# Graph attention over edges: the rests and low parts of a super in one VectorE operation each, and a new order of a step on three engines

## The chip, the cores and the metric

The kernel runs on one core of a Trainium2 chip. The metric is the device time of one execution in microseconds (us). The time before is the median of three runs, 2892.13 us (2888.07 to 2903.88).

## The reference

Four layers run in sequence on 3125 nodes with 256 features and 50000 edges: a graph convolution, a top-1 mixture of experts, a graph attention of four heads with 64 channels each, and a top-2 mixture of experts. The change lies in the graph attention. For every edge its core is this:

```python
e = x_l[src] + x_r[dst] + (ea @ W_e).reshape(-1, H, C)
e = jnp.where(e > 0, e, NEG_SLOPE * e)
logits = jnp.einsum('ehc,hc->eh', e, att)
m = jax.ops.segment_max(logits, dst, num_segments=N)
a = jnp.exp(logits - m[dst])
denom = jax.ops.segment_sum(a, dst, num_segments=N)
alpha = a / denom[dst]
out = jax.ops.segment_sum(x_l[src] * alpha[..., None], dst, num_segments=N)
```

## The kernel before

The edges are sorted by the bucket of 128 nodes in which their destination lies, and padded. A *super* is 256 edges of one bucket, in two halves of 128 (`SUB = 2`), with an edge on each of the 128 partitions. There are 220 supers. The kernel goes over them once, with a running maximum for every node (`g_mrun`) and running sums for every node (`g_acc`, 4 heads of 64 channels and one sum of exponentials). When the maximum of a bucket grows, its sums are scaled down by `l_cexp` first.

The work on a super is spread over six steps of a software pipeline. In step s, the stages 0 to 5 work on the supers s, s-1, ..., s-5. The code writes out all 225 steps, without a loop, and for each engine the function `step` says in which order the stages stand within a step. Nothing but this order and the semaphores decides when something runs; each engine takes its instructions in the order written. The stages, with the lines of the kernel before:

- Stage 0: VectorE makes the one-hot matrix `l_hot` of the destinations (L2024). TensorE transposes it and the edge attributes `l_stk` into one PSUM bank (L1980, L1982).
- Stage 1: ScalarE copies both to SBUF and makes the penalty `l_pen` from the one-hot matrix (L1882 to L1884). TensorE makes `l_ps_z`, the sum e of the reference (L1959 to L1963). ScalarE applies the ReLU (`l_rz`, L1916).
- Stage 2: TensorE makes the logits from `l_rz` (L1929, L1930). VectorE adds a linear part (`l_ls`, L2018). TensorE transposes the logits of each head along the free axis (`l_ps_lb`, eight transposes, L1972).
- Stage 3: VectorE finds the maximum of each node and head over the super (four operations of L2010, each with an accumulator read), the new running maximum `l_mnew` (L2031), and splits this into bf16 parts (`l_mrest` L2040, `l_mlow` L2050). TensorE brings the maximum back to the edges with six small matmuls (L1991, into columns of the bank `l_ps_ag`; called the maxima here). ScalarE makes `l_cexp` (L1911).
- Stage 4: VectorE makes `l_arg`, logit minus maximum (L2014), and cuts it off at 0 (L2021). ScalarE makes the exponential (L1900) and scales the rows of the second half by it (L1904); VectorE scales those of the first half (`l_val`, L2034). VectorE then splits the f32 values into bf16 parts: the upper 16 bits are read in place, `l_rest` is what is left (L2059, one operation for each half), and `l_low` what is left of that (L2066, one for each half).
- Stage 5: ScalarE scales the running sums by `l_cexp` (L1894, four operations). TensorE sums the values over the edges with the one-hot matrix (L1942, L1945, into `l_ps_ag`). VectorE adds this to `g_acc` (L2047).

`l_ps_lb` exists once, so the transposes of one super wait until the four maxima operations have read the one before. `l_ps_z` and `l_ps_ag` exist twice. SyncE loads the records of the edges and GpSimd gathers the rows of `x_l` up to ten supers ahead (L1851, L1866).

```python
dve.wait_ge(S["lb"], r3 + 1)
dve.wait_ge(S["hot_c"], 2 * r3 + 2)
dve.nop(nofuse=True)
```

Of the kernel before, what the change touches and what calls it, by code (L numbers as in the profile page):

```python
# [27 lines left out]
P = 128  # L28
# [9 lines left out]
SUB = 2  # L38
# [72 lines left out]
def live(s, lag, n):  # L111

    return 0 <= s - lag < n if isinstance(s, int) else True
# [1658 lines left out]
def attend(nc, K, A):  # L1772
# [8 lines left out]
    with ExitStack() as c:  # L1781
# [90 lines left out]
        def _(act):  # L1872
            act.preload_act_table(ACT.Exp)
            act.wait_ge(S["pb"], 1)

            def step(s, u, i, ctx):
                if live(s, 1, SUPERS):
                    r, v = s - 1, (u - 1) % U
                    act.wait_ge(S["stk_ps"], r + 1)
                    wait(act, S["md"], r - 3)  # L1880
                    wait(act, S["tm"], 4 * (r - 4))
                    act.activation(hot_b[:, v, :], ps_hot, ACT.Copy).then_inc(S["hot_c"], 1)  # L1882
                    act.activation(stk[:, v, :], ps_stk, ACT.Copy).then_inc(S["stk_c"], 1)
                    act.activation(pen[:, v, :], ps_hot, ACT.Identity, scale=FAR, bias=pen_b[:, :]  # L1884
                                   ).then_inc(S["hot_c"], 1)
                if live(s, 5, SUPERS):
                    r, v = s - 5, (u - 5) % U
                    accb = A["acc"][:, bass.ds(ctx[s - 5], 1), :].rearrange("p o c -> p (o c)")
                    act.wait_ge(S["c"], r + 1)
                    wait(act, S["acc"], r)  # L1890
                    act.nop(nofuse=True)
                    for h in range(HEADS):
                        head = accb[:, h * (HC + 1):(h + 1) * (HC + 1)]
                        ins = act.activation(head, head, ACT.Copy, scale=cexp[:, v, h:h + 1])  # L1894
                    ins.then_inc(S["sc"], 1)
                if live(s, 4, SUPERS):
                    r, v = s - 4, (u - 4) % U
                    act.wait_ge(S["arg"], r + 1)
                    wait(act, S["ag"], r - 1)
                    act.activation(val[:, v % 2, :, :, HC], arg[:, v, :, :], ACT.Exp).then_inc(S["a"], 1)  # L1900
                    act.wait_ge(S["a"], r + 1)
                    last = SUB - 1
                    for h in range(HEADS):
                        ins = act.activation(val[:, v % 2, last, h, 0:HC], rows[:, v, last, h * HC:(h + 1) * HC],  # L1904
                                             ACT.Copy, scale=val[:, v % 2, last, h, HC:HC + 1])
                    ins.then_inc(S["val1"], 1)
                if live(s, 3, SUPERS):
                    r, v = s - 3, (u - 3) % U
                    act.wait_ge(S["dm"], r + 1)
                    wait(act, S["sc"], r - 2)  # L1910
                    act.activation(cexp[:, v, :], dm[:, v, :], ACT.Exp).then_inc(S["c"], 1)  # L1911
                if live(s, 1, SUPERS):
                    r, v = s - 1, (u - 1) % U
                    wait(act, S["lg"], r - 1)
                    act.wait_ge(S["z"], r + 1)
                    act.activation(rz[:, v % 2, :, :], ps_z[v % 2][:, :, :], ACT.Relu).then_inc(S["rz"], 1)  # L1916
            run_straight(SUPERS, U, LAST, step, buckets(ENG.Activation))

        @block.tensor
        def _(pe):  # L1920
            def step(s, u, i, ctx):
# [10 lines left out]
                if live(s, 5, SUPERS):  # L1932
                    r, v = s - 5, (u - 5) % U
                    ag = ps_ag[v % 2]
                    pe.wait_ge(S["low"], SUB * r + SUB)
                    wait(pe, S["acc"], r - 1)
# [12 lines left out]
                if live(s, 1, SUPERS):  # L1949
# [6 lines left out]
                    for k in range(2):  # L1956
# [5 lines left out]
                        for piece in range(3):  # L1962
                            mm = pe.matmul(z, A["xr_p"][:, bass.ds(b, 1), piece, cols].rearrange("p o d -> p (o d)"),  # L1963
                                           hot_b[:, v, :], start=False, stop=(piece == 2))
                    mm.then_inc(S["z"], 1)
                if live(s, 2, SUPERS):
                    r, v = s - 2, (u - 2) % U
# [7 lines left out]
                if live(s, 0, SUPERS):  # L1975
# [8 lines left out]
                    mm.then_inc(S["stk_ps"], 1)  # L1984
                if live(s, 3, SUPERS):
                    r, v = s - 3, (u - 3) % U
                    pe.wait_ge(S["ml"], r + 1)
                    wait(pe, S["acc"], r - 1)
                    for j in range(SUB):
                        for n, part in enumerate((mlow[:, v, :], uppers(mrest[:, v, :]), uppers(mnew[:, v, :]))):  # L1990
                            mm = pe.matmul(ps_md[v % 2][:, j, :], hot_b[:, v, j * P:(j + 1) * P], part,  # L1991
                                           start=(n == 0), stop=(n == 2))
                    mm.then_inc(S["md"], 1)
            run_straight(SUPERS, U, LAST, step, buckets(ENG.PE))

        @block.vector
        def _(dve):
            def step(s, u, i, ctx):
# [3 lines left out]
                on3, on4, on5 = live(s, 3, SUPERS), live(s, 4, SUPERS), live(s, 5, SUPERS)  # L2002
                b3, b5 = early(dve, ctx[s - 3]) if on3 else None, early(dve, ctx[s - 5]) if on5 else None
                if on3:
                    m = A["mrun"][:, bass.ds(b3, 1), :].rearrange("p o h -> p (o h)")
# [3 lines left out]
                    for h in range(HEADS):  # L2009
                        dve.tensor_tensor_reduce(junk[:, h, :], ps_lb[:, h, :], pen[:, v3, :], 1.0, -3.0e38,  # L2010
                                                 ALU.add, ALU.max, tmax[:, v3, h:h + 1]).then_inc(S["tm"], 1)
                if on4:
                    dve.wait_ge(S["md"], r4 + 1)
                    dve.tensor_tensor(arg[:, v4, :, :], ls[:, v4, :, :], ps_md[v4 % 2], ALU.subtract).then_inc(S["sub"], 1)  # L2014
# [4 lines left out]
                if on4:  # L2019
                    dve.wait_ge(S["sub"], r4 + 1)  # L2020
                    dve.tensor_scalar(arg[:, v4, :, :], arg[:, v4, :, :], 0.0, None, ALU.min).then_inc(S["arg"], 1)  # L2021
                if live(s, 0, SUPERS):
# [29 lines left out]
                if on4:  # L2052
                    whole = [val[:, v4 % 2, j, :, :].rearrange("p h c -> p (h c)") for j in range(SUB)]
                    some = [rest[:, v4 % 2, j, :] for j in range(SUB)]
                    dve.wait_ge(S["val"], r4 + 1)
                    for j in range(SUB):
                        if j == SUB - 1:
                            dve.wait_ge(S["val1"], r4 + 1)
                        dve.tensor_tensor(some[j], whole[j], uppers(whole[j]), ALU.subtract).then_inc(S["rest"], 1)  # L2059
                if on3:  # L2060
                    dve.wait_ge(S["dm"], r3 + 1)
                    dve.tensor_scalar(m, mnew[:, v3, :], 1.0, None, ALU.mult).then_inc(S["mst"], 1)
                if on4:
                    for j in range(SUB):
                        dve.wait_ge(S["rest"], SUB * r4 + j + 1)
                        dve.tensor_tensor(low[:, v4 % 2, j, :], some[j], uppers(some[j]), ALU.subtract  # L2066
                                          ).then_inc(S["low"], 1)
            run_straight(SUPERS, U, LAST, step, buckets(ENG.DVE))

# [646 lines left out]
```

## Time and profile before

| | |
|---|---|
| median of 3 runs (range) | 2892.13 us (2888.07 to 2903.88) |
| the profiled execution's own time | 2878.0 us |
| its span | 2876.2 us |
| mean granted TensorE clock over the span | 0.841 |
| busy: TensorE matmuls / VectorE / ScalarE / GpSimd | 78% / 72% / 42% / 53% |
| the attention's loop, first to last `l_mlow` | 1452.0 to 2425.6 us |
| loop, 1500 to 1600 us: TensorE / VectorE / ScalarE / GpSimd busy | 99.97 / 100.00 / 85.97 / 47.17 us of 100 |

The profile is one execution. A row of a timeline gives the start and the length of an instruction, or of several alike merged into one row. VectorE's instructions overlap at their ends: the next one starts before the one in front has ended, so the cost of an instruction to VectorE is the distance from its start to the next start, and not its length. For the same reason a busy share of 100% does not say that no instruction waited.

### The profile page before, as it was taken

Reading aid. Unit: us, or ns where it says so; the run is one execution under the profiler, and the core shown is the slowest. Engines: PE = TensorE matmul, PEld = TensorE weight load, DVE = VectorE, ACT = ScalarE, POOL = GpSimd, SP = SyncE. Lnnn points to the kernel's source line nnn. Section 1 sums busy time; section 2 is a strip of 40 time slices with the busy share of each in tenths; the row PEclk is TensorE's granted clock in tenths of the full one; section 3 lists DMA queues with packets and bytes.
Section 4 is the critical chain, followed back from the end, with each engine's and each line's share of the span. In section 5 each row is a group of like instructions: output and inputs, shape, how many; then the busy total and the mean of one; then the engine's idle time right before and its main releaser. Section 6 shows DMA issues by size and latency. Waiting matters only on the chain. (4 is left out here: it accounts for less than half of the span.)

```text
span 2876.2 us, 58548 instructions
## 1 busy us (share of the span) xinstructions
PE 2246.0 (78%) x15327; PEld 1721.9 (60%) x15327; DVE 2061.8 (72%) x8090; ACT 1213.6 (42%) x4032; POOL 1529.3 (53%) x1526
## 2 busy tenths in 40 slices
PE   5885576777753999427099999999999998348994
PEld 4783234433321566214089999999999997236663
DVE  8785778766656211368089999999999998675455
ACT  1772100000001222214078888888888887821110
POOL 0335877777777777767654444444444441004441
PEclk9886778855656999759599999999999999568997
DMA  5402343543361343224033333333323333252224
GB/s 174 144 27 57 82 104 101 152 100 101 99 101 63 113 143 109 64 59 142 23 90 73 74 74 75 75 75 73 73 73 75 75 73 75 89 206 61 65 63 152
DMA packets 261544, 262.10 MB, mean 91 GB/s; under 512 B 145699, under 2 KB 214141, under 8 KB 260850
## 3 DMA queue, kind: packets, MB, share of 16 engines
q0 software_dynamic: 63808, 147.58, 19.7%
q1 hardware_dynamic: 189378, 103.29, 13.0%
q10 hardware_dynamic: 8048, 7.57, 0.8%
q8 instruction: 137, 2.24, 0.3%
q14 instruction: 173, 1.42, 0.2%
HBM read 196.23 MB, written 62.07 MB: 90 GB/s over the span
## 5 line engine op out<-in xcount | busy, mean ns | idle before, releaser
L1866 POOL DMA_INDIRECT l_rows<-xl_tab,l_ra x440 | 462.9, 1052 | 498.0 <-DMA l_ra<-rec_a 408.3
L984 PE MATMUL c_ps<-room_a 128*128 128x256 f32 x864 | 397.4, 572 | 178.4 <-DVE room_a L1119 97.2
L963 POOL DMA_INDIRECT room_a<-h_tab,c_rec x432 | 451.6, 1045 | 134.5 <-issue 95.7
L866 POOL DMA_INDIRECT rec_a<-room_a x390 | 380.3, 975 | 119.2 <-issue 117.4
L984 PEld LDWEIGHTS c_ps<-room_a 128*128 128x128 f32 x864 | 190.4, 263 | 380.8 <-DVE room_a L1119 267.3
L2010 DVE CUSTOM_DVE_ANT_0 l_junk<-l_ps_lb,l_pen 128x256 bf16<-128x256 f32 x880 | 319.3, 419 | 5.9 <-PE l_ps_lb L1972 4.3
L1126 DVE TENSOR_TENSOR x_sb<-x_sb,c_ps 128x256 f32 x432 | 181.8, 421 | 149.5 <-PE c_ps L984 135.6
L1929 PE MATMUL l_bank_l<-g_att_d,l_rz 128*128 128x4 f32 x1760 | 238.3, 256 | 4.6 <-ACT l_rz L1916 1.8
L1904 ACT ACTIVATE l_val<-l_rows,l_val 128x64 f32<-128x64 f32 x880 | 234.2, 337 | 7.1
L1894 ACT ACTIVATE g_acc<-g_acc,l_cexp x880 | 234.0, 345 | 1.1 <-issue 0.9
L1929 PEld LDWEIGHTS l_bank_l<-g_att_d,l_rz 128*128 128x128 f32 x1760 | 219.3, 191 | 21.5 <-ACT l_rz L1916 6.6
L1269 ACT ACT_TABLE_LOAD x1 | 1.3, 1283 | 541.6 <-PEq L897 541.6
L1972 PE MATMUL l_ps_lb<-ident,l_ls 128*128 128x128 f32 x1760 | 228.3, 273 | 0.5 <-DVE l_ls L2018 0.5
L1963 PE MATMUL l_ps_z<-l_hot_b,g_xr_p 128*128 128x256 bf16 x1320 | 217.5, 273 | 0.0
L1972 PEld LDWEIGHTS l_ps_lb<-ident,l_ls 128*128 128x128 f32 x1760 | 198.3, 137 | 3.5 <-DVE l_ls L2018 0.6
L1959 PE MATMUL l_ps_z<-ident,l_rows 128*128 128x128 f32 x880 | 176.6, 283 | 4.3 <-DMA l_rows<-xl_tab,l_ra 4.3
L1119 DVE TENSOR_SCALAR room_a<-iota_f,c_rec 128x128 f32<-128x128 f32 x432 | 156.2, 362 | 19.5 <-DMA c_rec<-rec_c 14.1
L2059 DVE TENSOR_TENSOR l_rest<-l_val 128x260 f32<-128x260 f32 x440 | 167.7, 422 | 0.0
L2066 DVE TENSOR_TENSOR l_low<-l_rest 128x260 bf16<-128x260 f32 x440 | 167.6, 422 | 0.0
L540 POOL DMA_INDIRECT rec_c<-p_recs,room_a x52 | 59.3, 1140 | 174.0 <-DVE p_recs L797 162.1
L873 DVE CAST room_a<-src_f 128x5 int32<-128x5 f32 x78 | 14.9, 190 | 187.8 <-DMA rec_a<-room_a 187.8
L2024 DVE TENSOR_TENSOR l_hot<-iota_f,l_ra 128x256 bf16<-128x256 f32 x220 | 92.1, 418 | 75.7 <-DMA l_ra<-rec_a 75.7
(538 smaller groups left out, 5709.6 us busy)
## 6 DMA issues: line engine op xcount, KB each, us to landing
m_w<-in_L_ffn_w SPq DMA_DIRECT2D x16, 1024.0 KB, 7.9
rec_a<-room_a SPq DMA_DIRECT2D x110, 102.0 KB
l_ra<-rec_a SPq DMA_DIRECT2D x220, 51.0 KB, 2.1
e_w<-in_L_ffn_W SPq DMA_DIRECT2D x16, 512.0 KB, 10.1
l_rows<-xl_tab,l_ra POOLq DMA_INDIRECT x440
room_a<-h_tab,c_rec POOLq DMA_INDIRECT x432, 2.8
xrr_tab<-q_xrr SPq DMA_DIRECT2D x25, 256.0 KB, 2.8
f_xrr<-xrr_tab SPq DMA_DIRECT2D x5, 1280.0 KB, 13.9
```

The costliest lines, as they stand in the source:

```text
L866: pool.indirect_dma_start(K["rec_a"], bass.IndirectOffsetOnAxis(ap=K["stage_i"][:, u, k:k + 1], axis=0), K["stage_r"][:, u, k, :], None).t ...
L963: pool.indirect_dma_start(rows[:, u, :], None, K["h_tab"], bass.IndirectOffsetOnAxis(ap=rec[:, n % RSLOTS, k, 0:1].bitcast(I32), axis=0)). ...
L984: pe.matmul(ps[s % NB][:, :], hot[:, u, :], rows[:, u, :], start=True, stop=True).then_inc(s_agg, 1)
L1126: dve.tensor_tensor(xb, xb, ps[v % NB][:, :], ALU.add).then_inc(s_add, 1)
L1866: pool.indirect_dma_start(rows[:, u, j, :], None, K["xl_tab"], bass.IndirectOffsetOnAxis(ap=ra[:, u, j, A_SRC:A_SRC + 1].bitcast(I32), axi ...
L1894: ins = act.activation(head, head, ACT.Copy, scale=cexp[:, v, h:h + 1])
L1904: ins = act.activation(val[:, v % 2, last, h, 0:HC], rows[:, v, last, h * HC:(h + 1) * HC], ACT.Copy, scale=val[:, v % 2, last, h, HC:HC + 1])
L1929: pe.matmul(lg, rz[:, v % 2, k, cols], A["att_d"][:, k, :], start=(k == 0), stop=False)
L1959: pe.matmul(z[:, j * P:(j + 1) * P], rows[:, v, j, cols], ident[:, :], is_transpose=True, start=(j == 0), stop=False)
L1963: mm = pe.matmul(z, A["xr_p"][:, bass.ds(b, 1), piece, cols].rearrange("p o d -> p (o d)"), hot_b[:, v, :], start=False, stop=(piece == 2))
L1972: mm = pe.transpose(ps_lb[:, h, j * P:(j + 1) * P], ls[:, v, j, h:h + 1].to_broadcast([P, P]), ident[:, :])
L2010: dve.tensor_tensor_reduce(junk[:, h, :], ps_lb[:, h, :], pen[:, v3, :], 1.0, -3.0e38, ALU.add, ALU.max, tmax[:, v3, h:h + 1]).then_inc(S[ ...
```

## The change

The two operations on `l_rest` become one of 520 columns, and so do the two on `l_low`; the semaphores count accordingly. On VectorE, `l_arg` and its cut-off move to the start of a step, ahead of the maxima operations. On TensorE, the six matmuls of the maxima move from the end of a step to before the transposes of the logits. On ScalarE, the exponential moves to the start of a step, the scaling of the second half goes between the copies and `l_pen`, and the scaling of the sums goes to the end of the step, one step earlier in the pipeline than before.

```diff
@@ ScalarE
             def step(s, u, i, ctx):
+                if live(s, 4, SUPERS):
+                    r, v = s - 4, (u - 4) % U
+                    act.wait_ge(S["arg"], r + 1)
+                    wait(act, S["ag"], r - 1)
+                    act.activation(val[:, v % 2, :, :, HC], arg[:, v, :, :], ACT.Exp).then_inc(S["a"], 1)
                 if live(s, 1, SUPERS):
...
                     act.activation(stk[:, v, :], ps_stk, ACT.Copy).then_inc(S["stk_c"], 1)
-                    act.activation(pen[:, v, :], ps_hot, ACT.Identity, scale=FAR, bias=pen_b[:, :]
-                                   ).then_inc(S["hot_c"], 1)
-                if live(s, 5, SUPERS):
-                    r, v = s - 5, (u - 5) % U
...
                     ins.then_inc(S["val1"], 1)
+                if live(s, 1, SUPERS):
+                    r, v = s - 1, (u - 1) % U
+                    act.activation(pen[:, v, :], ps_hot, ACT.Identity, scale=FAR, bias=pen_b[:, :]
+                                   ).then_inc(S["hot_c"], 1)
...
+                if live(s, 4, SUPERS):
+                    r, v = s - 4, (u - 4) % U
+                    accb = A["acc"][:, bass.ds(ctx[s - 4], 1), :].rearrange("p o c -> p (o c)")
+                    act.wait_ge(S["c"], r + 1)
+                    wait(act, S["acc"], r)
...
@@ TensorE
-                    pe.wait_ge(S["low"], SUB * r + SUB)
+                    pe.wait_ge(S["low"], r + 1)
...
+                if live(s, 3, SUPERS):
+                    r, v = s - 3, (u - 3) % U
+                    pe.wait_ge(S["ml"], r + 1)
+                    wait(pe, S["acc"], r - 1)
...
@@ VectorE
+                if on4:
+                    dve.wait_ge(S["md"], r4 + 1)
+                    dve.tensor_tensor(arg[:, v4, :, :], ls[:, v4, :, :], ps_md[v4 % 2], ALU.subtract).then_inc(S["sub"], 1)
+                    dve.wait_ge(S["sub"], r4 + 1)
+                    dve.tensor_scalar(arg[:, v4, :, :], arg[:, v4, :, :], 0.0, None, ALU.min).then_inc(S["arg"], 1)
                 if on3:
...
                 if on4:
-                    whole = [val[:, v4 % 2, j, :, :].rearrange("p h c -> p (h c)") for j in range(SUB)]
-                    some = [rest[:, v4 % 2, j, :] for j in range(SUB)]
+                    whole = val[:, v4 % 2, :, :, :].rearrange("p j h c -> p (j h c)")
+                    some = rest[:, v4 % 2, :, :].rearrange("p j c -> p (j c)")
                     dve.wait_ge(S["val"], r4 + 1)
-                    for j in range(SUB):
-                        if j == SUB - 1:
-                            dve.wait_ge(S["val1"], r4 + 1)
-                        dve.tensor_tensor(some[j], whole[j], uppers(whole[j]), ALU.subtract).then_inc(S["rest"], 1)
+                    dve.wait_ge(S["val1"], r4 + 1)
+                    dve.tensor_tensor(some, whole, uppers(whole), ALU.subtract).then_inc(S["rest"], 1)
...
                 if on4:
-                    for j in range(SUB):
-                        dve.wait_ge(S["rest"], SUB * r4 + j + 1)
-                        dve.tensor_tensor(low[:, v4 % 2, j, :], some[j], uppers(some[j]), ALU.subtract
-                                          ).then_inc(S["low"], 1)
+                    dve.wait_ge(S["rest"], r4 + 1)
+                    dve.tensor_tensor(low[:, v4 % 2, :, :].rearrange("p j c -> p (j c)"), some, uppers(some), ALU.subtract
+                                      ).then_inc(S["low"], 1)
```

VectorE before, from the end of one step into the next, past the first of the four maxima operations (L1840 is register work for the bucket's address):

```order
L2050 TENSOR_TENSOR l_mlow<-l_mrest 128x4
L2059 TENSOR_TENSOR l_rest<-l_val 128x260 x2
L2062 TENSOR_SCALAR g_mrun<-l_mnew 128x4
L2066 TENSOR_TENSOR l_low<-l_rest 128x260 x2
L1840 REGISTER_ALU x2
L1840 ISA
L2010 ISA l_junk,l_tmax<-l_ps_lb,l_pen 128x256
...
L2014 TENSOR_TENSOR l_arg<-l_ls,l_ps_ag 128x8
L2018 TENSOR_TENSOR l_ls<-l_bank_l,l_rows 128x8
L2021 TENSOR_SCALAR l_arg<-l_arg 128x8
```

VectorE now, at the same place (L2019 is the line of the maxima operations, L2024 that of `l_ls`):

```order
L2053 TENSOR_TENSOR l_mlow<-l_mrest 128x4
L2060 TENSOR_TENSOR l_rest<-l_val 128x520
L2063 TENSOR_SCALAR g_mrun<-l_mnew 128x4
L2066 TENSOR_TENSOR l_low<-l_rest 128x520
L1840 REGISTER_ALU x2
L1840 ISA
L2010 TENSOR_TENSOR l_arg<-l_ls,l_ps_ag 128x8
L2012 TENSOR_SCALAR l_arg<-l_arg 128x8
L2019 ISA l_junk,l_tmax<-l_ps_lb,l_pen 128x256
...
L2024 TENSOR_TENSOR l_ls<-l_bank_l,l_rows 128x8
```

The pairs of 260 columns have become single operations of 520. The cut-off stands directly behind the subtraction whose result it waits for, with the maxima operations and their separate wait directly behind it; before, the operation on `l_ls` stood between the subtraction and the cut-off.

TensorE before, from the last matmul on `l_ps_z` of a step to the first one on the logits of the next:

```order
L1963 MATMUL l_ps_z<-l_hot_b,g_xr_p 128x256
L1972 MATMUL l_ps_lb<-ident,l_ls 128x128 x8
L1980 MATMUL l_bank_t<-ident_b,l_hot 128x128 x2
L1982 MATMUL l_bank_t<-ident_b,l_ra 96x128 x2
L1991 MATMUL l_ps_ag<-l_mlow,l_hot_b 128x4
...
L1929 MATMUL l_bank_l<-g_att_d,l_rz 128x4 x2
```

TensorE now, at the same place (L1976 are the maxima, L1985 the transposes of the logits, L1933 the logits):

```order
L1967 MATMUL l_ps_z<-l_hot_b,g_xr_p 128x256
L1976 MATMUL l_ps_ag<-l_mlow,l_hot_b 128x4
...
L1985 MATMUL l_ps_lb<-ident,l_ls 128x128 x8
L1993 MATMUL l_bank_t<-ident_b,l_hot 128x128 x2
L1995 MATMUL l_bank_t<-ident_b,l_ra 96x128 x2
L1933 MATMUL l_bank_l<-g_att_d,l_rz 128x4 x2
```

The six matmuls of the maxima, which wait for `l_mlow`, now stand ahead of the eight transposes that the maxima operations of the next step read.

## Rows read from the trace of the kernel before

**Rows 1.** Windows: busy us (x instructions) of PE, PEld, DVE, ACT, POOL; granted clock, DMA.
```profile
1500.00:1600.00 100.00, 99.97 (x1088) 93.29 (x1087) 100.00 (x520) 85.97 (x319) 47.17 (x45) 1.00 0.31 74
```
**Rows 2.** Timeline of VectorE, one step: start us, length us, line, operation, tiles.
```profile
1501.89 0.41 DVE L2010 CUSTOM_DVE_ANT_0 l_junk<-l_ps_lb,l_pen 128x256 bf16<-128x256 f32 x1
...
1503.27 0.15 DVE L2014 TENSOR_TENSOR l_arg<-l_ls,l_ps_ag 128x8 f32<-128x8 f32 x1
1503.35 0.15 DVE L2018 TENSOR_TENSOR l_ls<-l_bank_l,l_rows 128x8 f32<-128x8 f32 x1
1503.46 0.17 DVE L2021 TENSOR_SCALAR l_arg<-l_arg 128x8 f32<-128x8 f32 x1
1503.54 0.42 DVE L2024 TENSOR_TENSOR l_hot<-iota_f,l_ra 128x256 bf16<-128x256 f32 x1
...
1504.43 0.47 DVE L2047 TENSOR_TENSOR g_acc<-g_acc,l_ps_ag 128x309 f32 x1
1504.82 0.16 DVE L2050 TENSOR_TENSOR l_mlow<-l_mrest 128x4 bf16<-128x4 f32 x1
1504.89 0.76 DVE L2059 TENSOR_TENSOR l_rest<-l_val 128x260 f32<-128x260 f32 x2
...
1505.64 0.76 DVE L2066 TENSOR_TENSOR l_low<-l_rest 128x260 bf16<-128x260 f32 x2
1506.32 0.42 DVE L2010 CUSTOM_DVE_ANT_0 l_junk<-l_ps_lb,l_pen 128x256 bf16<-128x256 f32 x1
```
**Rows 3.** One line over the whole loop: count, min/median/max ns, first and last start.
```profile
L2050 DVE TENSOR_TENSOR l_mlow<-l_mrest x220: 148/156/164, 1452.0 to 2425.6; 128x4 bf16<-128x4 f32 x110
```
**Rows 4.** Timelines of TensorE, its weight loads and ScalarE in the same step.
```profile
1504.13 0.90 PEld L1972 LDWEIGHTS l_ps_lb<-ident,l_ls 128*128 128x128 f32 x8
...
1504.23 1.03 PE L1972 MATMUL l_ps_lb<-ident,l_ls 128*128 128x128 f32 x8
...
1504.98 0.57 ACT L1916 ACTIVATE l_rz<-l_ps_z 128x512 f32<-128x512 f32 x1
...
1505.27 0.10 PEld L1991 LDWEIGHTS l_ps_ag<-l_mlow,l_hot_b 128*128 128x128 bf16 x1
...
1505.43 0.10 PEld L1991 LDWEIGHTS l_ps_ag<-l_mnew,l_hot_b 128*128 128x128 bf16 x1
1505.60 0.52 PEld L1929 LDWEIGHTS l_bank_l<-g_att_d,l_rz 128*128 128x128 f32 x4
```
**Rows 5.** Waits of ScalarE, 1500 to 2300 us: waiter, releaser, total us, times, longest.
```profile
ACT l_val L1900 <- DVE l_arg L2021: 112.7, 178, 1.1
```
**Rows 6.** Timeline of VectorE in the stage after the loop: two operations 512 wide, one 256.
```profile
2441.54 1.62 DVE L2192 TENSOR_TENSOR g_xr_p<-f_xrr,f_ps_z 128x512 f32<-128x512 f32 x3 [5.94 <-DMA f_xrr<-xrr_tab]
```
**Rows 7.** Timeline of VectorE in a late step, where no `l_ls` is left to make.
```profile
2424.05 0.16 DVE L2014 TENSOR_TENSOR l_arg<-l_ls,l_ps_ag 128x8 f32<-128x8 f32 x1
2424.25 0.17 DVE L2021 TENSOR_SCALAR l_arg<-l_arg 128x8 f32<-128x8 f32 x1
2424.43 0.16 DVE L2031 TENSOR_TENSOR l_mnew<-l_tmax,g_mrun 128x4 f32<-128x4 f32 x1
```
**Rows 8.** Timelines of TensorE and VectorE, an early step: maxima operations wait for the transposes.
```profile
1451.99 1.04 PE L1972 MATMUL l_ps_lb<-ident,l_ls 128*128 128x128 f32 x8
...
1453.20 0.43 DVE L2010 CUSTOM_DVE_ANT_0 l_junk<-l_ps_lb,l_pen 128x256 bf16<-128x256 f32 x1 [0.95 <-PE l_ps_lb L1972]
```
**Rows 9.** Timelines of VectorE and weight loads, two late steps: the maxima wait for `l_mlow`.
```profile
2425.57 0.16 DVE L2050 TENSOR_TENSOR l_mlow<-l_mrest 128x4 bf16<-128x4 f32 x1
...
2425.78 0.10 PEld L1991 LDWEIGHTS l_ps_ag<-l_mlow,l_hot_b 128*128 128x128 bf16 x1 [2.17 <-DVE l_mlow L2050]
...
2425.92 0.10 PEld L1991 LDWEIGHTS l_ps_ag<-l_mnew,l_hot_b 128*128 128x128 bf16 x1
...
2416.98 0.10 PEld L1991 LDWEIGHTS l_ps_ag<-l_mlow,l_hot_b 128*128 128x128 bf16 x1
...
2417.20 0.10 PEld L1991 LDWEIGHTS l_ps_ag<-l_mnew,l_hot_b 128*128 128x128 bf16 x1
```

More of the change, by code:

```diff
@@ L1883, in step @@
                     act.activation(stk[:, v, :], ps_stk, ACT.Copy).then_inc(S["stk_c"], 1)
-                    act.activation(pen[:, v, :], ps_hot, ACT.Identity, scale=FAR, bias=pen_b[:, :]
-                                   ).then_inc(S["hot_c"], 1)
-                if live(s, 5, SUPERS):
-                    r, v = s - 5, (u - 5) % U
[L1888 to L1895, printed above, removed]
                 if live(s, 4, SUPERS):
                     r, v = s - 4, (u - 4) % U
-                    act.wait_ge(S["arg"], r + 1)
-                    wait(act, S["ag"], r - 1)
-                    act.activation(val[:, v % 2, :, :, HC], arg[:, v, :, :], ACT.Exp).then_inc(S["a"], 1)
                     act.wait_ge(S["a"], r + 1)
@@ L1916, in step @@
                     act.activation(rz[:, v % 2, :, :], ps_z[v % 2][:, :, :], ACT.Relu).then_inc(S["rz"], 1)
+                if live(s, 4, SUPERS):
[3 more added lines that the diff above has]
+                    wait(act, S["acc"], r)
+                    act.nop(nofuse=True)
+                    for h in range(HEADS):
+                        head = accb[:, h * (HC + 1):(h + 1) * (HC + 1)]
+                        ins = act.activation(head, head, ACT.Copy, scale=cexp[:, v, h:h + 1])
+                    ins.then_inc(S["sc"], 1)
             run_straight(SUPERS, U, LAST, step, buckets(ENG.Activation))
@@ L1965, in step @@
                     mm.then_inc(S["z"], 1)
+                if live(s, 3, SUPERS):
+                    r, v = s - 3, (u - 3) % U
+                    pe.wait_ge(S["ml"], r + 1)
+                    wait(pe, S["acc"], r - 1)
+                    for j in range(SUB):
+                        for n, part in enumerate((mlow[:, v, :], uppers(mrest[:, v, :]), uppers(mnew[:, v, :]))):
+                            mm = pe.matmul(ps_md[v % 2][:, j, :], hot_b[:, v, j * P:(j + 1) * P], part,
+                                           start=(n == 0), stop=(n == 2))
+                    mm.then_inc(S["md"], 1)
                 if live(s, 2, SUPERS):
@@ L1984, in step @@
                     mm.then_inc(S["stk_ps"], 1)
[L1985 to L1988, printed above, removed]
-                    for j in range(SUB):
[L1990 to L1993, printed above, removed]
             run_straight(SUPERS, U, LAST, step, buckets(ENG.PE))
@@ L2011, in step @@
                                                  ALU.add, ALU.max, tmax[:, v3, h:h + 1]).then_inc(S["tm"], 1)
-                if on4:
-                    dve.wait_ge(S["md"], r4 + 1)
-                    dve.tensor_tensor(arg[:, v4, :, :], ls[:, v4, :, :], ps_md[v4 % 2], ALU.subtract).then_inc(S["sub"], 1)
                 if live(s, 2, SUPERS):
@@ L2018, in step @@
                     dve.tensor_tensor(ls[:, v, :, :], ps_lg, rows[:, v, :, D:ROW_L], ALU.add).then_inc(S["ls"], 1)
-                if on4:
-                    dve.wait_ge(S["sub"], r4 + 1)
-                    dve.tensor_scalar(arg[:, v4, :, :], arg[:, v4, :, :], 0.0, None, ALU.min).then_inc(S["arg"], 1)
                 if live(s, 0, SUPERS):
@@ L2063, in step @@
                 if on4:
-                    for j in range(SUB):
-                        dve.wait_ge(S["rest"], SUB * r4 + j + 1)
-                        dve.tensor_tensor(low[:, v4 % 2, j, :], some[j], uppers(some[j]), ALU.subtract
-                                          ).then_inc(S["low"], 1)
+                    dve.wait_ge(S["rest"], r4 + 1)
+                    dve.tensor_tensor(low[:, v4 % 2, :, :].rearrange("p j c -> p (j c)"), some, uppers(some), ALU.subtract
+                                      ).then_inc(S["low"], 1)
             run_straight(SUPERS, U, LAST, step, buckets(ENG.DVE))
```

## The prediction

> **What bounds the kernel now.** I read the windows first. In the loop over the supers VectorE is busy for all of 100 us and TensorE for nearly all of it, at the full granted clock of 1.00; ScalarE has 14 us to spare [rows 1]. Two engines at 100% can't both be the bound, since lengths of overlapping instructions hide short waits, so I went to the timelines of one step and counted from start to start.
>
> VectorE's step runs from the first maxima operation at 1501.89 to the next at 1506.32, 4.43 us, and the instructions in it follow each other without a hole; the only one that starts late is the cut-off L2021, which follows L2018 after 0.11, where L2018 follows L2014 after 0.08 [rows 2]. The reader is to see in the same rows that L2014 lasts 0.15, though L2018 starts 0.08 after it: an instruction that does not wait starts before the one in front has ended. L2021 waits for L2014, and starts 0.04 after its end.
>
> TensorE has a hole. The last weight load of the maxima is at 1505.43, the next could follow 0.03 later (six of them start from 1505.27 to 1505.43), but the logits of the next super start at 1505.60, when ScalarE's ReLU has ended at 1505.55 [rows 4]. So TensorE needs 4.43 - 0.14 = 4.29 us for a step. ScalarE waits 112.7 / 178 = 0.63 us of each step for VectorE's cut-off [rows 5]. VectorE sets the pace. A step's time counts 219 times between the first and the last of 220 supers; their distance is 973.6 us [rows 3], 4.45 a step, so about 0.02 a step are small stalls, which I leave as they are.
>
> **The change part by part, in us of a step of VectorE.**
>
> *Two operations become one of 520 columns, twice.* The pair on `l_low` takes 0.68 from 1505.64 to 1506.32, and the pair on `l_rest` the same: 0.75 to 1505.64, less 0.07 for L2062 between them, an operation of four columns like L2050 (1504.82 to 1504.89) [rows 2]. One operation of 260 is thus 0.34. Three operations one behind the other, two 512 wide and one 256, last 1.62 in all; the last is 0.42 long, so the wide ones take 0.60 from start to start [rows 6]. The 252 columns between 260 and 512 cost 0.26, and 520 columns take 0.61. Saved: 2 x (0.68 - 0.61) = 0.14.
>
> *`l_low` now waits for all of `l_rest`.* Before, its first half waited for a result two operations old, which cost nothing. The pair is 0.76 long and its second starts 0.34 in, so an operation of 260 is 0.42 long, 0.08 more than the step to the next start; one of 520 then ends after 0.69. With the 0.04 that L2021 shows between an end and its waiter, `l_low` starts 0.73 after `l_rest`; without the wait it would be 0.61 + 0.07 for L2062 = 0.68. Added: 0.05.
>
> *Subtraction, cut-off, and the maxima behind them.* Before, L2014, L2018 and L2021 take 1503.27 to 1503.54, 0.27 together [rows 2]. Now nothing stands between subtraction and cut-off. The trace has that case in the last steps, where L2018 has no super left: 0.20 from L2014 to L2021 [rows 7], and by the steady rows 0.15 + 0.04 = 0.19. I take 0.19. Behind the cut-off stand the maxima, with a separate wait for the transposes and the penalty. What such a wait costs behind a waiting instruction no row of before shows. From below it is 0.08, as from L2021 to L2024, if it is dealt with while the cut-off still waits. From above it is 0.18, as from L2021 to L2031, an instruction that also has a separate wait ahead of it [rows 7]. The nearest row is an early step in which the maxima wait for the transposes: these end at 1453.03, the maxima start at 1453.20 [rows 8]. Of these 0.17, 0.03 to 0.04 are the way from an end to a waiter; about 0.14 are left for the wait itself, and 0.01 for its start behind the cut-off's. I take 0.15, since the sequencer seems to hold everything behind an instruction that waits: the 0.18 of [rows 7] are 0.10 more than without a wait in front, though the maxima awaited there had long been there. `l_ls` moves and keeps 0.08. Sum now 0.19 + 0.15 + 0.08 = 0.42, against 0.27. Added: 0.15.
>
> The net is -0.14 + 0.05 + 0.15 = 0.06; unrounded starts would lie between 0.05 and 0.06, and I take 0.055. VectorE's step becomes 4.48, and 219 of them make 12 us more. With the bounds of the separate wait the net runs from -0.01 (4.42) to 0.09 (4.52), -3 to +19 us.
>
> A rule of the Trainium skill speaks about the first two of these terms. "VectorE: DVE Perf Modes", section "The DRAIN you can't avoid", says that the next operation starts only when the pipeline is empty and that a semaphore costs nothing extra, so that one should reduce operations, not waits. By that rule the two added waits were free, and only the 0.14 would be left. The trace does not agree: L2018 starts 0.07 before L2014 ends, and L2021, which waits, does not [rows 2].
>
> *TensorE: the maxima before the transposes.* The twelve small instructions are the same. They now wait for `l_mlow` of the same step, and behind them stand the transposes, which VectorE reads at the start of the next step. The hole at the logits goes, since the ReLU now has the time of the maxima, the transposes and stage 0 to finish, and TensorE's wait of 4.48 - 4.29 = 0.19 comes to stand at the maxima. Whether that is late for VectorE is the round from the maxima operations by way of `l_mlow` and the transposes back to them. From the first maxima operation to L2050 it is 2.93 [rows 2]; less the 0.27 that leave and with the 0.08 of `l_ls`, 2.74. L2050 is 0.16 long; its waiter starts 0.05 behind its end, and five weight loads later 0.14 have passed, so 0.17 with the sixth [rows 9]. The transposes take from the load at 1504.13 to 1505.26, 1.13 [rows 4], and the maxima operations start 0.17 after that [rows 8]. The round is 2.74 + 0.16 + 0.05 + 0.17 + 1.13 + 0.17 = 4.42: 0.06 less than VectorE's own 4.48. The cover is thin, but it holds.
>
> *ScalarE.* The exponential gets its input earlier, so the 0.63 of waiting goes; its work of about 3.8 a step still fits. The copies come one short operation later, needed only when TensorE reaches `l_ps_z`; the scaling of the second half still ends before VectorE's `l_rest` starts, half a step later; the scaling of the sums moves to the end of the step, where it waits for L2047 of the super before, which then has been done for long, and is needed by L2047 half a step later. All of this lies beside VectorE's step. I cost it at nothing; were that cover gone, L2047 or `l_rest` would start late by the length of the delay. SyncE's loads and GpSimd's gathers keep their releasers and run supers ahead.
>
> *The sum.* The profiled execution took 2878.0 us; with 12 us more it is 2890. The median of the runs shown, 2892.13, lies 14 us above the profiled one, so I carry the difference to it: 2904.
>
> **The rivals.**
>
> *A, slower: the round through the transposes sets the step.* It decides from 4.48 on, 0.06 above what I worked out. Against it stand the rows of one step; for it, that the weight loads of the maxima after a wait took 0.22 for five in another late step instead of 0.14 [rows 9], and any further delay of TensorE in this stretch now lands on VectorE, where before a hole of 0.14 took it up. With 0.22 and 0.03 more for the wait in front of the maxima the round is 4.53, 0.10 above before: +22 us, 2914.
>
> *B, no change: the separate wait is dealt with while the cut-off waits.* Then 0.08 stands for 0.15, the step is 4.42 or 4.41, and the time 2889. Page "Perfetto Trace Analysis", section "DVE / Act Engine Instruction", of the Trainium skill has it that way: a waiting instruction goes to a wait queue, and the sequencer goes on. Rows 7 speak against it, as said above, but from a single kind of instruction.
>
> *C, faster: waits on VectorE's own results cost nothing.* The step would be 4.43 - 0.14 = 4.29, and TensorE's 4.29 the bound beside it: 0.14 x 219 = 30 us less, 2862. The two starts of L2021 [rows 2, 7] speak against it; for it, that fewer operations is what VectorE's start-to-start pays for.
>
> **How the numbers follow.** 0.5% of the time, about what a measurement can tell from no change, is 14.5 us. My forecast, +8 to +17 us, has a chance of 0.50; A 0.20, B 0.20, C 0.08, and 0.02 are left for something slower that I don't see. Of the forecast's half, 0.15 lies over 14.5 us. Faster is C, 0.08. Within 0.5% is 0.35 of the forecast and all of B, 0.55. Slower is 0.15 + 0.20 + 0.02 = 0.37. The likeliest time is 2904, with its own range from 2899 to 2911. The range for 8 in 10 takes in B below and most of A above, and some us for the spread of medians: 2884 to 2917.
>
> **What would show it.** In the changed profile VectorE's step should be 4.47 to 4.49 from one L2019 to that of the next step. L2060 and L2066 should each be 0.69 long, with L2066 starting 0.73 after L2060. The cut-off L2012 should start 0.19 after L2010, and L2019 0.15 after L2012. TensorE should have its hole of about 0.19 before the first load of L1976, and none before L1933; ScalarE none before its exponential that matters. If L2019 starts more than 0.17 after L2012, right behind the end of L1985, A is right; if 0.08, B; if L2066 starts 0.61 + 0.07 after L2060 and L2012 0.08 after L2010, C. The forecast is wrong if the step is below 4.43 or above 4.51, or if the attention's loop is as it was and the time changes elsewhere.

## The result, and the profile after

After the change the kernel takes 2906.51 us (median of 14 runs, 2895.52 to 2916.51), beside 2889.35 us for the kernel before on the same chips (14 runs, 2880.51 to 2910.19). The ratio is 1.0053, with a 95% interval from 1.0032 to 1.0074: slower by about 15 us by the ratio and 17.2 by the medians, where 12 were forecast. The profiled execution of after took 2905.56 us with a span of 2903.8. One of the ten executions of a later run (only `l_low` merged) took 8317.72 us at a granted clock of 0.538, and its median below is that of the other nine.

The loop first. The line of `l_mlow` stands at both ends of the loop, as in [rows 3]; the columns are the same.

```profile
L2053 DVE TENSOR_TENSOR l_mlow<-l_mrest x220: 147/156/163, 1460.3 to 2451.2; 128x4 bf16<-128x4 f32 x110
```

From the first start to the last it is 990.9 us, where [rows 3] give 973.6: 17.3 us more in 219 steps. The median distance between neighbouring starts is 4.492 us, where before it was 4.425. The two profiled executions lie 27.6 us apart, more than the loop explains. About 7 us of that have already arisen when the attention's first `l_hot` starts, in code that the change doesn't touch, and the rest comes at the ends of the loop and behind it. In the nine profiles of this document that first start lies anywhere from 1435.0 to 1446.2 us. The medians of many runs are 17 us apart, so I read the loop as the change and the rest of this one execution as its scatter.

The windows of after, with the columns of [rows 1]:

```profile
1500.00:1600.00 100.00, 98.94 (x1072) 88.47 (x1070) 99.24 (x467) 84.47 (x311) 42.69 (x45) 1.00 0.30 75
```

VectorE handles fewer instructions (467, where before there were 520) and is busy all the same, since the lengths of overlapping instructions cover its short waits; the share of busy time alone tells nothing here. The clock is 1.00 in both. One step in VectorE's timeline, to be laid beside [rows 2]:

```profile
1504.63 0.69 DVE L2060 TENSOR_TENSOR l_rest<-l_val 128x520 f32<-128x520 f32 x1
1505.24 0.16 DVE L2063 TENSOR_SCALAR g_mrun<-l_mnew 128x4 f32 x1
1505.36 0.70 DVE L2066 TENSOR_TENSOR l_low<-l_rest 128x520 bf16<-128x520 f32 x1
1505.97 0.16 DVE L2010 TENSOR_TENSOR l_arg<-l_ls,l_ps_ag 128x8 f32<-128x8 f32 x1
1506.16 0.22 DVE L2012 TENSOR_SCALAR l_arg<-l_arg 128x8 f32<-128x8 f32 x1
1506.31 0.43 DVE L2019 CUSTOM_DVE_ANT_0 l_junk<-l_ps_lb,l_pen 128x256 bf16<-128x256 f32 x1
...
1507.69 0.16 DVE L2024 TENSOR_TENSOR l_ls<-l_bank_l,l_rows 128x8 f32<-128x8 f32 x1
1507.77 0.42 DVE L2027 TENSOR_TENSOR l_hot<-iota_f,l_ra 128x256 bf16<-128x256 f32 x1
...
1509.04 0.16 DVE L2053 TENSOR_TENSOR l_mlow<-l_mrest 128x4 bf16<-128x4 f32 x1
1509.12 0.70 DVE L2060 TENSOR_TENSOR l_rest<-l_val 128x520 f32<-128x520 f32 x1
```

Read it from start to start. Three starts are late, and each is an instruction behind a wait: `l_low` starts 0.12 after L2063, where an operation of four columns takes 0.08 if what comes behind it has nothing left to wait for (L2053 to L2060); the cut-off starts 0.19 after the subtraction; the first maxima operation starts 0.15 after the cut-off.

TensorE's weight loads and matmuls in the same step, the place of [rows 4 and 9]:

```profile
1509.25 0.10 PEld L1976 LDWEIGHTS l_ps_ag<-l_mlow,l_hot_b 128*128 128x128 bf16 x1 [0.31 <-DVE l_mlow L2053]
...
1509.40 0.85 PEld L1985 LDWEIGHTS l_ps_lb<-ident,l_ls 128*128 128x128 f32 x8
```
```profile
1509.43 1.07 PE L1985 MATMUL l_ps_lb<-ident,l_ls 128*128 128x128 f32 x8
...
1510.55 0.56 PE L1933 MATMUL l_bank_l<-g_att_d,l_rz 128*128 128x4 f32 x4
```

The hole stands at the maxima now, and from their first load to the logits TensorE runs through. The waits from 1500 to 2300 us (columns as in [rows 5]) say the same for all steps of that stretch:

```profile
ACT l_cexp L1905 <- DVE l_dm L2045: 62.4, 176, 0.7
ACT l_rz L1910 <- PE l_ps_z L1967: 59.0, 172, 0.5
PEld l_ps_ag L1976 <- DVE l_mlow L2053: 57.4, 178, 0.7
...
ACT l_val L1881 <- DVE l_arg L2012: 3.2, 12, 0.4
```

ScalarE's 112.7 us of waiting for the cut-off [rows 5] are 3.2; it waits for `l_dm` and for `l_ps_z` instead, and of the other engines only GpSimd still waits for ScalarE (11.0 us in all). TensorE waits for VectorE, so VectorE still sets the pace.

### The profile page after: what moved, and what is told of

The parts are those of the page before. It is cut to its first block and busy times, and to the rows that moved or that the text cites. A ratio compares the mean times of both kernels' runs of the same rounds, so it can differ in the third digit from the quotient of the medians.

```text
span 2903.8 us, 58328 instructions
## 1 busy us (share of the span) xinstructions
PE 2268.7 (78%) x15327; PEld 1706.2 (59%) x15327; DVE 2067.5 (71%) x7650; ACT 1218.2 (42%) x4032; POOL 1500.7 (52%) x1526
## 5 line engine op out<-in xcount | busy, mean ns | idle before, releaser
L1866 POOL DMA_INDIRECT l_rows<-xl_tab,l_ra x440 | 428.6, 974 | 551.0 <-DMA l_ra<-rec_a 445.3
L2019 DVE CUSTOM_DVE_ANT_0 l_junk<-l_ps_lb,l_pen 128x256 bf16<-128x256 f32 x880 | 321.2, 421 | 7.1 <-PE l_ps_lb L1985 6.3
L1985 PE MATMUL l_ps_lb<-ident,l_ls 128*128 128x128 f32 x1760 | 236.4, 278 | 0.0
L1933 PE MATMUL l_bank_l<-g_att_d,l_rz 128*128 128x4 f32 x1760 | 229.4, 251 | 0.3 <-ACT l_rz L1910 0.3
L1933 PEld LDWEIGHTS l_bank_l<-g_att_d,l_rz 128*128 128x128 f32 x1760 | 221.9, 193 | 0.5 <-ACT l_rz L1910 0.5
L1985 PEld LDWEIGHTS l_ps_lb<-ident,l_ls 128*128 128x128 f32 x1760 | 188.1, 137 | 0.3
L1910 ACT ACTIVATE l_rz<-l_ps_z 128x512 f32<-128x512 f32 x220 | 131.4, 597 | 85.2 <-PE l_ps_z L1967 85.0
L2066 DVE TENSOR_TENSOR l_low<-l_rest 128x520 bf16<-128x520 f32 x220 | 154.0, 700 | 0.0
L2060 DVE TENSOR_TENSOR l_rest<-l_val 128x520 f32<-128x520 f32 x220 | 152.7, 694 | 0.0
```

Of the source, the lines that this page charges most:

```text
L1866: pool.indirect_dma_start(rows[:, u, j, :], None, K["xl_tab"], bass.IndirectOffsetOnAxis(ap=ra[:, u, j, A_SRC:A_SRC + 1].bitcast(I32), axi ...
L1933: pe.matmul(lg, rz[:, v % 2, k, cols], A["att_d"][:, k, :], start=(k == 0), stop=False)
L1985: mm = pe.transpose(ps_lb[:, h, j * P:(j + 1) * P], ls[:, v, j, h:h + 1].to_broadcast([P, P]), ident[:, :])
```

## The experiments

In all of them the step is the median distance of neighbouring `l_mlow` starts, and a ratio is against the kernel before, timed on the same chip.

**Both merges alone, in the order of before.** In the kernel before, `l_rest` and `l_low` become operations of 520 columns; nothing moves.

```diff
-                    for j in range(SUB):
-                        if j == SUB - 1:
-                            dve.wait_ge(S["val1"], r4 + 1)
-                        dve.tensor_tensor(some[j], whole[j], uppers(whole[j]), ALU.subtract).then_inc(S["rest"], 1)
+                    dve.wait_ge(S["val1"], r4 + 1)
+                    dve.tensor_tensor(some, whole, uppers(whole), ALU.subtract).then_inc(S["rest"], 1)
...
```

> The order of before on all engines, with one operation of 520 columns for l_rest and one for l_low. Theory (VectorE's start-to-start sum decides): a step of 4.42 us loses 0.14 - 0.05 for l_low's wait = 0.085 and becomes 4.34; 219 steps make 18 to 19 us less than before, ratio 0.9936. Rival C (a wait on VectorE's own result costs nothing): TensorE's 4.29 decides, 29 us less, 0.990, and l_low starts 0.68 after l_rest, not 0.73. Rival: merging gives nothing, since TensorE or ScalarE sets the step: 1.000.

Measured: 2911.07 us, ratio 1.0080 [1.0054, 1.0105], step 4.541. The run came out on the other side of what was expected. ScalarE's timeline and VectorE's show why:

```profile
1501.39 0.22 ACT L1900 ACTIVATE l_val<-l_arg 128x8 f32<-128x8 f32 x1 [0.80 <-DVE l_arg L2021]
1501.64 1.06 ACT L1904 ACTIVATE l_val<-l_rows,l_val 128x64 f32<-128x64 f32 x4
```
```profile
1502.55 0.15 DVE L2050 TENSOR_TENSOR l_mlow<-l_mrest 128x4 bf16<-128x4 f32 x1
1502.81 0.70 DVE L2057 TENSOR_TENSOR l_rest<-l_val 128x520 f32<-128x520 f32 x1
1503.43 0.19 DVE L2060 TENSOR_SCALAR g_mrun<-l_mnew 128x4 f32 x1
1503.54 0.70 DVE L2063 TENSOR_TENSOR l_low<-l_rest 128x520 bf16<-128x520 f32 x1
```

ScalarE scales the second half of `l_val` until 1502.70, and the merged `l_rest`, which needs both halves, starts only at 1502.81, 0.26 after L2050 where 0.07 would do. In the pair only the second operation had to wait for that half, and it started 0.34 later. So the merge costs 0.19 here before it saves anything; with the 0.05 for `l_low`'s wait, against 0.12 saved by the two merges, that is the 0.12 by which the step is longer. In the changed kernel `l_rest` starts 0.08 after L2053, since the second half is ready in time; ScalarE's timeline there, in the step of VectorE shown above:

```profile
1507.06 1.06 ACT L1894 ACTIVATE l_val<-l_rows,l_val 128x64 f32<-128x64 f32 x4
```

It ends at 1508.12, 1.00 before `l_rest` starts. This is worth something to the merge, and my sum did not contain it. It isn't the exponential's new place on ScalarE that does it alone: in the run with the merge alone ScalarE sits idle for 0.80 before the exponential, until VectorE's cut-off is done. So the cut-off's earlier place on VectorE is needed for it; how much ScalarE's own new order adds, no run here shows.

**The new order alone, with the pairs kept.** The changed kernel with the two `for j in range(SUB)` loops of before on `l_rest` and `l_low`.

> The new order on all engines, with the pairs of 260 columns kept. Theory: the subtraction, the cut-off and the maxima behind them cost 0.14 to 0.15 more a step than before, nothing is saved: 4.57 us, 31 us more than before, ratio 1.011. If the merging is what made the changed kernel slower, this one is at before's time or faster: 1.000. If the round through the transposes decides, 4.36 + nothing: the step stays VectorE's, so the trace shows no wait of the maxima for l_ps_lb.

Measured: 2916.18 us, ratio 1.0092 [1.0067, 1.0117], step 4.571. The cut-off starts 0.187 after the subtraction and the maxima operations 0.148 after that. The order alone costs 4.571 - 4.425 = 0.146 a step; merging the pairs in it gives back 4.571 - 4.492 = 0.079. These are the sum's 0.15 on one side and its 0.14 - 0.05 = 0.09 on the other, the second measured within the new order.

**Only `l_low` merged, in the order of before.**

```diff
-                    for j in range(SUB):
-                        dve.wait_ge(S["rest"], SUB * r4 + j + 1)
-                        dve.tensor_tensor(low[:, v4 % 2, j, :], some[j], uppers(some[j]), ALU.subtract
-                                          ).then_inc(S["low"], 1)
+                    dve.wait_ge(S["rest"], SUB * r4 + SUB)
+                    part = rest[:, v4 % 2, :, :].rearrange("p j c -> p (j c)")
+                    dve.tensor_tensor(low[:, v4 % 2, :, :].rearrange("p j c -> p (j c)"), part, uppers(part), ALU.subtract
+                                      ).then_inc(S["low"], 1)
...
```

> Before, with l_low alone as one operation and l_rest still as a pair, so that its first half does not wait for ScalarE's scaling of the second half. Theory (in e1 the merged l_rest waited for that scaling): no such wait here; l_low saves 0.07 and adds 0.04 for its own wait: step 4.39 to 4.40, 4 to 7 us less than before, ratio 0.998. Rival (an operation of 520 columns is itself what costs in e1, or another engine sets the step): 4.47 to 4.54 again, ratio 1.005 or above.

Measured: 2883.59 us, ratio 0.9992 [0.9969, 1.0015], step 4.407. `l_low` starts 0.114 after L2062 instead of 0.07, and takes 0.618 from start to start instead of 0.68: 0.02 gained a step, too little for the timing to tell from nothing.

**TensorE's order alone.** In the kernel before, the block of the maxima moves ahead of the transposes; VectorE and ScalarE stay.

```diff
+                if live(s, 3, SUPERS):
+                    r, v = s - 3, (u - 3) % U
+                    pe.wait_ge(S["ml"], r + 1)
...
                 if live(s, 2, SUPERS):
                     r, v = s - 2, (u - 2) % U
                     pe.wait_ge(S["ls"], r + 1)
...
```

> Before, with TensorE's new order alone (the six matmuls of the maxima ahead of the transposes). Theory: with VectorE's old order the way from the first maxima operation to l_mlow is 2.93 us, so the round by the transposes is 2.93 + 0.16 + 0.05 + 0.15 + 1.09 + 0.17 = 4.55, above VectorE's 4.42: step 4.55, 28 us more than before, ratio 1.010, with VectorE waiting for l_ps_lb in each step. Rival: TensorE's order costs nothing, since the transposes only need to end before the next step: 1.000.

Measured: 2936.46 us, ratio 1.0171 [1.0146, 1.0195], step 4.683: the direction is right, and the size is about twice what I expected (0.26 a step, not 0.13). TensorE's, VectorE's and ScalarE's timelines:

```profile
1506.62 1.07 PE L1981 MATMUL l_ps_lb<-ident,l_ls 128*128 128x128 f32 x8
```
```profile
1505.23 0.15 DVE L2031 TENSOR_TENSOR l_mnew<-l_tmax,g_mrun 128x4 f32<-128x4 f32 x1
1505.36 0.43 DVE L2034 TENSOR_TENSOR l_val<-l_rows,l_val 128x256 f32<-128x256 f32 x1
...
1507.06 0.76 DVE L2066 TENSOR_TENSOR l_low<-l_rest 128x260 bf16<-128x260 f32 x2
1507.86 0.42 DVE L2010 CUSTOM_DVE_ANT_0 l_junk<-l_ps_lb,l_pen 128x256 bf16<-128x256 f32 x1
```
```profile
1503.26 0.38 ACT L1882 ACTIVATE l_hot_b<-l_bank_t 128x256 bf16<-128x256 bf16 x1 [0.94 <-PE l_bank_t L1991]
...
1505.12 0.21 ACT L1900 ACTIVATE l_val<-l_arg 128x8 f32<-128x8 f32 x1
```

The part I expected: the transposes end at 1507.69 and the maxima operations start 0.17 behind them, 0.80 after L2066 where [rows 2] have 0.68. The part I missed: ScalarE's copies wait for stage 0's transposes, which now end later, and hold the exponential behind them back to 1505.33; VectorE's L2034 needs it and starts 0.13 after L2031 in this step, 0.195 in the median. A delay of TensorE reaches VectorE on two ways here. In the changed kernel the exponential is no longer behind those copies, so it has only the first.

**The next step's subtraction ahead of `l_low`.** In the changed kernel L2010 moves up, between L2063 and L2066. It then fills the time in which `l_low` would wait for `l_rest`, and `l_low` fills the time in which the cut-off would wait for the subtraction.

```diff
                 if on4:
-                    dve.wait_ge(S["md"], r4 + 1)
-                    dve.tensor_tensor(arg[:, v4, :, :], ls[:, v4, :, :], ps_md[v4 % 2], ALU.subtract).then_inc(S["sub"], 1)
                     dve.wait_ge(S["sub"], r4 + 1)
...
                     dve.tensor_scalar(m, mnew[:, v3, :], 1.0, None, ALU.mult).then_inc(S["mst"], 1)
+                    dve.wait_ge(S["md"], r3 + 1)
+                    dve.tensor_tensor(arg[:, v3, :, :], ls[:, v3, :, :], ps_md[v3 % 2], ALU.subtract).then_inc(S["sub"], 1)
```

> The changed kernel, but the subtraction for the next step stands ahead of l_low, so that l_low and the cut-off both have an operation between them and what they wait for, and the separate wait of the maxima comes behind an instruction that doesn't wait. Theory: VectorE's own sum falls from 4.49 to 4.26 us a step; then the round from the maxima by l_mlow and the transposes back to them decides, which in the changed trace is 4.36: step 4.36, 29 us less than the changed kernel, 14 us less than before, ratio 0.995; the maxima wait for l_ps_lb in nearly every step. If the two added waits aren't the cause of the loss: 4.49 and 1.005. If the round isn't a bound: 4.29 to 4.31 and 0.990.

Measured: 2872.77 us, ratio 0.9948 [0.9928, 0.9967], step 4.357. VectorE's timeline and, under it, TensorE's:

```profile
1508.81 0.69 DVE L2058 TENSOR_TENSOR l_rest<-l_val 128x520 f32<-128x520 f32 x1
1509.42 0.16 DVE L2061 TENSOR_SCALAR g_mrun<-l_mnew 128x4 f32 x1
1509.49 0.16 DVE L2063 TENSOR_TENSOR l_arg<-l_ls,l_ps_ag 128x8 f32<-128x8 f32 x1
1509.56 0.69 DVE L2066 TENSOR_TENSOR l_low<-l_rest 128x520 bf16<-128x520 f32 x1
1510.17 0.16 DVE L2010 TENSOR_SCALAR l_arg<-l_arg 128x8 f32<-128x8 f32 x1
1510.36 0.42 DVE L2017 CUSTOM_DVE_ANT_0 l_junk<-l_ps_lb,l_pen 128x256 bf16<-128x256 f32 x1
```
```profile
1509.12 1.07 PE L1985 MATMUL l_ps_lb<-ident,l_ls 128*128 128x128 f32 x8
```

Nothing waits for the operation in front any more: 0.61 and 0.07, 0.07, 0.61. Only the maxima operations are late, 0.19 behind the cut-off, and here it is the round: the transposes end at 1510.19, and L2017 starts 0.17 later.

**The same, with the transposes signalled in halves.** TensorE signals after two heads and after four, and VectorE waits for each half. The separate wait stays.

```diff
-                    mm.then_inc(S["lb"], 1)
+                        if h % 2 == 1:
+                            mm.then_inc(S["lb"], 1)
...
-                    dve.wait_ge(S["lb"], r3 + 1)
                     dve.wait_ge(S["hot_c"], 2 * r3 + 2)
-                    dve.nop(nofuse=True)
                     for h in range(HEADS):
+                        if h % 2 == 0:
+                            dve.wait_ge(S["lb"], 2 * r3 + h // 2 + 1)
+                            dve.nop(nofuse=True)
```

> The kernel with the subtraction ahead of l_low (e3), and TensorE signals the transposes of the logits after two heads and after four, so that the first two maxima operations wait only for the first half. Theory: the round through the transposes loses the second half, 4 x 0.109 = 0.44 us, and falls to 3.92; VectorE's own 4.26 and TensorE's own 4.29 are left: step 4.29 to 4.31, 1% less than before, ratio 0.990, some 12 us less than e3. The cut-off stands in front of the separate wait here too, but does not wait itself: if the sequencer is held only by a waiting instruction, the first maxima operation follows the cut-off after 0.08; if a separate wait costs its 0.15 wherever it stands, after 0.15, and the step is VectorE's 4.33. If the round isn't what held e3: 4.36, ratio 0.995.

Measured: 2847.72 us, ratio 0.9875 [0.9850, 0.9901], step 4.277; the best of all, and ahead of both kernels. VectorE's timeline:

```profile
1505.86 0.17 DVE L2011 TENSOR_SCALAR l_arg<-l_arg 128x8 f32<-128x8 f32 x1
1505.93 0.42 DVE L2019 CUSTOM_DVE_ANT_0 l_junk<-l_ps_lb,l_pen 128x256 bf16<-128x256 f32 x1
```

The maxima operations start 0.07 after the cut-off although the separate wait still stands between them. Its windows and its waits from 1500 to 2300 us:

```profile
1500.00:1600.00 100.00, 100.00 (x1123) 94.36 (x1122) 99.82 (x489) 83.99 (x326) 45.39 (x47) 1.00 0.31 77
```
```profile
ACT l_rz L1910 <- PE l_ps_z L1967: 124.9, 187, 1.0
...
PEld l_ps_ag L1976 <- DVE l_mlow L2053: 0.9, 5, 0.2
```

TensorE hardly waits for VectorE now. Its step of 4.28 is what it needs by itself, for which the prediction had worked out 4.29, and it is the bound beside VectorE, whose starts add up to 4.26 (sum of the medians).

**The changed kernel with the halves signalled.** The same edit of the signals, with VectorE's order as the change left it.

> The changed kernel with the same two signals for the transposes, and nothing else. Theory: VectorE's own sum, 4.49 us a step, decides there, and the round (4.36) lies below it: no gain, step 4.49, ratio to before 1.005 as the changed kernel. Rival A (the round sets the changed kernel's step): 4.29 to 4.42, ratio 0.99 to 1.00.

Measured: 2901.00 us, ratio 1.0051 [1.0032, 1.0071], step 4.487. What the maxima operations wait for is ready earlier, and the step stays as it was: in the changed kernel the round is not the bound.

One variant wasn't tried: L2050 behind `l_mlow`, so that TensorE's maxima start earlier. L2050 reads the bank `l_ps_ag` into which the maxima are written, and the kernel lets them wait for it (`wait(pe, S["acc"], r - 1)`), so nothing would start earlier unless the tiles moved too.

## Why the prediction was right

**The bound.** VectorE set the pace before and sets it after: [rows 5] show ScalarE waiting for it before, and the waits above show TensorE waiting for it after. The run with the subtraction moved changes the place of one VectorE instruction and nothing else, and the step falls by 0.135.

**Two merges, 0.14 saved.** The 520 columns of `l_rest` take 0.610 from start to start, the forecast being 0.61; those of `l_low` take 0.618. So the saving is 0.13.

**`l_low` waits for `l_rest`, 0.05 added.** It starts 0.728 after `l_rest` (median; forecast 0.73). With another instruction in that place it follows after its ordinary 0.07, so this is the wait and nothing else.

**Subtraction, cut-off, maxima operations, 0.15 added.** 0.190 and 0.148 in the medians, for 0.19 and 0.15; `l_ls` 0.078 for 0.08. The order alone measures it as 0.146.

**The sum.** It gave 0.055 a step, and 0.067 was measured; of the 0.012 between them 0.008 is `l_low`'s longer operation and 0.006 the first maxima operation, which takes 0.349 from start to start where before it took 0.343; rounding of the terms makes the small difference that is left. Over 219 steps the medians make 14.7 us (0.067 x 219), and the forecast 12.0. The loop of the two profiled executions grew by 17.3. Its first two steps make 4.1 of that beyond the medians (6.91 and 5.73 us, where before took 3.78 and 4.63), and the others give back 1.4. These steps my sum did not contain: the changed kernel with the halves signalled has 6.91 too, the new order with the pairs 4.02, and what makes them long no run shows.

The time of 2904 came out at 2906.5, and that this is so near is partly luck: the medians lie 17.2 apart and not 12, but 14 runs of the kernel before give 2889.35, 2.8 below the 2892.13 from which I counted.

**TensorE.** Its hole went to the maxima, and none is left before the logits, as said. The rows give 57.4 / 178 = 0.32 for it, not 0.19. That is not the same measure: a part of the idle time before the load is made good right behind it. From the last load on `l_ps_z` to the second of the maxima it is 0.429 (sum of the medians), and 0.216 in the run with the halves signalled, where TensorE runs through. So the wait costs 0.21, as the steps have it too (4.492 - 4.277 = 0.215), for the forecast's 0.19. The round is 4.36 in after, worked out with its own rows, not 4.42: the six loads of the maxima take 0.15 instead of 0.17 and the transposes 1.10 instead of 1.13. So the cover is 0.13 and not 0.06.

**Rival A falls.** Signalling half of the transposes earlier does not shorten the changed kernel's step. But the round is not far away: with the subtraction moved the step is 4.357, and there the round does decide.

**Rival B falls, and the reason I gave is sharper now.** The separate wait is not dealt with while the cut-off waits (0.148), and it costs nothing when the cut-off does not wait (0.073, the halves signalled). So it is neither the wait by itself nor its kind. The halves signalled do not explain it either, since with them and the order of after it is still 0.149. The trace has the separate wait itself, as an instruction of VectorE's sequencer (count, min/median/max ns, first and last start); from 1505 to 1507 us, first in the changed kernel and then with the subtraction moved and the halves signalled, where the second of the two is the wait for the second half:

```profile
L2017 DVEq EVENT_SEMAPHORE  x1: 50/50/50, 1506.2 to 1506.2; - x1
```
```profile
L2018 DVEq EVENT_SEMAPHORE  x2: 21/54/88, 1505.5 to 1506.0; - x2
```

In the changed kernel it starts 0.013 to 0.015 after the start of the cut-off in each of 217 steps, though the transposes have ended 0.16 before the cut-off starts (median); it lasts 0.050, and the maxima operation starts 0.084 after its end, 0.148 together. In the other run it starts at 1505.5, while `l_low` still runs and before the cut-off starts at 1505.86. So here a separate wait behind a waiting instruction is handled only after that instruction is released. The sentence of the Trainium skill in "Perfetto Trace Analysis", section "DVE / Act Engine Instruction", by which the sequencer goes on behind a waiting instruction, is not borne out here for a separate wait behind one.

**Rival C falls.** The waits on VectorE's own results cost 0.05 and 0.12 a step (0.118 for 0.071, 0.190 for 0.074); with the subtraction moved, so that the result has ended by its reader's turn, they cost nothing (0.07 from start to start). The rule of the Trainium skill, "VectorE: DVE Perf Modes", section "The DRAIN you can't avoid", that a semaphore costs nothing extra, does not agree with the runs: it holds where the result has ended by its reader's turn, and not where the reader comes sooner. The early start of L2018, which the prediction set against that section, does not speak against it: the section itself says that a next operation that is not held starts earlier.

**What my reasons lacked.** I costed ScalarE's new order at nothing, and in the changed kernel that is so, with 1.00 to spare before `l_rest`. But I did not see that the merge needs the scaling of the second half to come early: in the order of before the merged `l_rest` waits 0.19 for it. My expectation of the merge alone, 0.9936, missed this. That of TensorE's order alone followed only one of the two ways on which TensorE's delay reaches VectorE.

## What to carry to other kernels

Count an engine's step from start to start, and give each wait on an operation that has not ended by then its price; then put enough independent work between the two, as with the subtraction here, and the price goes. One short operation was not enough: in the kernel before only `l_ls` stood between the subtraction and the cut-off, and the cut-off still came 0.117 after `l_ls`, where 0.074 would do. A merged operation inherits the latest of the waits of its parts, so look up when each of its inputs is ready before counting what a smaller number of instructions saves. When such waits were gone here, the round through the other engines was next, and a signal after half of the work shortened it.

## What the runs showed of the hardware

A waiting VectorE instruction also delays the one behind it when a separate wait stands between them: 0.148 us from start to start behind a waiting cut-off, 0.073 behind one that doesn't wait, with a separate wait in both. The separate wait starts only 0.014 after the waiting cut-off has started, and 0.37 ahead of the one that doesn't wait (medians).

The same `l_low` of 520 columns took 0.618 from start to start where it waits for `l_rest` with only L2063 between, and 0.61 with the subtraction between as well. `l_rest` shows the same: 0.618 where it waits for ScalarE (the merge alone), 0.610 where it doesn't wait.
